# MoE with GELU: the routing maxima moved to a chunk's first expert group, the first weight term behind the third group's GELUs, and four experts ahead of the last attention transposes

## The edit

On VectorE `route_top` of the next chunk goes from group 1 to group 0 and `route_weights` from group 2 to group 1. On ScalarE `weight_high` goes from behind the fourth group's GELUs to behind the third's, ahead of `out_centre`; `weight_mid` ahead of the fourth group's GELUs; and `weight_copy` ahead of `rows_high`. On TensorE `rows_T` of the chunk after next goes from ahead of the fourth group's `second` to behind it and behind `weights8_T`. In chunk 0 two more experts and their weights are issued ahead of the last attention transposes, the copy of these and their product follow the second group's GELUs, and the residual and norm of the attention's last chunk come later on VectorE and GpSimd.

```diff
--- before.py
+++ after.py
@@ -932,9 +932,9 @@
                 if back:
                     out_scale(c - 1)
 
+            gelu_step(0, False, True, True)
             out_rows(CHUNKS - 1)
             out_norm(CHUNKS - 1)
-            gelu_step(0, False, True, True)
             for i in range(0, CHUNKS - 3):
                 gelu_step(i + 1, True, True, True)
             gelu_step(CHUNKS - 2, True, True, False)
@@ -1517,13 +1517,17 @@
                 pe.wait_ge(mT_ready, 2)
                 weights_of(0, 0, 0)
                 weights_of(0, 0, 1)
+                router(1, 1)
+                hidden_of(0, 0, 2)
+                hidden_of(0, 0, 3)
+                weights_of(0, 0, 2)
+                weights_of(0, 0, 3)
                 weights_T(CHUNKS - 1, 3, last_T_ps, 0)
-                router(1, 1)
                 values_out(CHUNKS - 1, 3)
 
             def gelu_step(c, par, back, front, more):
                 for g in range(GROUPS1):
-                    if back or g > 0:
+                    if back or g > 1:
                         for e in (2 * g, 2 * g + 1):
                             hidden_of(c, par, e)
                         if g == 0:
@@ -1532,10 +1536,6 @@
                             weights_of(c, par, e)
                     if g == 0 and front and back:
                         router(c + 1, 1 - par)
-                    if g == 3 and more:
-                        if not back:
-                            pe.wait_ge(o_read, CHUNKS)
-                        rows_T(c + 2)
                     if g > 0:
                         if g == 1:
                             offsets(c, par)
@@ -1544,6 +1544,10 @@
                         second(c - 1, 1 - par, GROUPS1 - 1)
                     if g == 3 and front:
                         weights8_T(c + 1)
+                    if g == 3 and more:
+                        if not back:
+                            pe.wait_ge(o_read, CHUNKS)
+                        rows_T(c + 2)
 
             first_group()
             gelu_step(0, 0, False, True, True)
@@ -1929,26 +1933,28 @@
 
             def gelu_step(c, par, back, front, more):
                 for g in range(GROUPS1):
+                    if g == 3 and front:
+                        weight_mid(c + 1)
                     after(act, sec_done, c * GROUPS1 + (g - 1))
                     for e in (2 * g, 2 * g + 1):
                         act.wait_ge(h1_done, c * EXPERTS1 + (e + 1))
                         go(hid[e % 4], mlp_ps[e % 2][:], ACT.Gelu, bias=e1_b[:, e:e + 1]).then_inc(h1_ready, 1)
                         if e == 0 and not back:
                             weight_copy(0, 0)
-                    if g == 0 and not back:
+                    if g == 1 and not back:
                         copy_pT(CHUNKS - 1, 3, values_ps=last_T_ps)
                     if g == 0 and more:
                         rows_centre(c + 2)
-                    if g == 2 and back:
-                        out_centre(c - 1)
+                    if g == 2:
+                        if front:
+                            weight_high(c + 1)
+                        if back:
+                            out_centre(c - 1)
                     if g == 3:
                         if front:
-                            weight_high(c + 1)
-                            weight_mid(c + 1)
+                            weight_copy(c + 1, 1 - par)
                         if more:
                             rows_high(c + 2, par)
-                        if front:
-                            weight_copy(c + 1, 1 - par)
 
             gelu_step(0, 0, False, True, True)
             for i in range(0, CHUNKS // 2 - 2):
@@ -2568,21 +2574,22 @@
                 for g in range(GROUPS1):
                     for e in (2 * g, 2 * g + 1):
                         weigh(c, e)
-                    if g == 0 and not back:
-                        take_out(CHUNKS - 1)
-                    if g == 0 and more:
-                        rows_sum(c + 2)
+                    if g == 0:
+                        if c == 1:
+                            out_var(CHUNKS - 1)
+                        if more:
+                            rows_sum(c + 2)
+                        if front:
+                            route_top(c + 1)
                     if g == 1:
-                        if not back:
-                            out_var(CHUNKS - 1)
                         if back:
                             moe_sum(c - 1, 1 - par)
                         if more:
                             rows_var(c + 2)
                         if front:
-                            route_top(c + 1)
-                    if g == 2 and front:
-                        route_weights(c + 1)
+                            route_weights(c + 1)
+                        if not back:
+                            take_out(CHUNKS - 1)
                     if g == 3:
                         if back:
                             moe_var(c - 1)
```

## The program it belongs to

```python
# x: (64, 64, 64) -> 4096 tokens of width D = 64; E = 8 experts, K = 2, hidden H = 128
xn = (x - mean(x)) * rsqrt(var(x) + EPS) * gamma + beta
logits = xn @ Wr + br                              # router, 8 per token
top_vals, top_idx = top_k(logits, 2)
w_full = one_hot(top_idx) weighted with softmax(top_vals)
y = 0
for e in range(8):                                 # dense: every expert for every token
    h = gelu(xn @ W1[e] + b1[e], approximate=False)
    y += (h @ W2[e] + b2[e]) * w_full[:, e]
out = layernorm(x + y)
```

## The kernel as it stood

| what | us |
|---|---|
| median of three runs | 2204.06 |
| profiled execution, its own time | 2199.65 |
| its span | 2197.9 |
| first GELU of chunks 0, 1, 2, 3, 4 starts at | 2068.87, 2089.20, 2103.72, 2119.69, 2134.29 |
| granted TensorE clock, 2103 to 2118 | 0.94 |
| PE, DVE, ACT, POOL busy in these 15 us | 13.47, 11.20, 9.63, 6.04 |
| `route_weights` (DVE), alone in chunk 0, from 2082.29 to 2083.78 | 1.49 |
| `weight_high`, `weight_mid`, `weight_copy`, `rows_high` (ACT) | 0.23, 0.23, 0.59, 0.58 |
| `out_centre` (ACT), from 2096.83 to the next GELU at 2098.49 | 1.66 |
| `out_rows` chain on POOL in chunk 0 starts, `rows_scale(2)` ends | 2074.79, 2084.93 |

### One profiled run, no edit

The page is one execution under the profiler, slowest core; times in us unless marked ns, Lnnn a source line. Parts: engine busy times, 40 slices in busy tenths (PEclk is TensorE's granted clock), DMA queues, the critical chain, the costliest instruction groups (busy, mean ns, idle before and its releaser), DMA issues.

```text
span 2197.9 us, 49848 instructions
## 1 busy us (share of the span) xinstructions
PE 2096.2 (95%) x19120; PEld 1616.3 (74%) x19120; DVE 1490.7 (68%) x2523; ACT 1250.1 (57%) x2701; POOL 477.4 (22%) x806
## 2 busy tenths in 40 slices
PE   6999999999999999999999999999998899999797
PEld 4777777777777777777777777776555567877665
DVE  4666667666667666666766666776666668888465
ACT  2555555555555555555555555554565449999765
POOL 3100000100000010000001001101666626566533
PEclk9999999999999999999999999999999969999899
DMA  3000000000000000000000000000000000000000
GB/s 105 4 2 3 3 3 3 2 4 2 4 4 2 3 3 4 3 2 4 2 3 3 4 3 2 2 1 1 1 2 1 1 2 4 4 3 4 2 9 14
DMA packets 58225, 12.44 MB, mean 6 GB/s; under 512 B 55183, under 2 KB 56911, under 8 KB 57807
## 3 DMA queue, kind: packets, MB, share of 16 engines
q1 hardware_dynamic: 58063, 10.15, 2.7%
HBM read 9.09 MB, written 1.05 MB: 5 GB/s over the span
## 4 chain that ended last, share of the span: by engine, by line
PE 78%; issue 9%; POOL 6%; ACT 4%; DVE 3%; SPq 0%; DMA 0%; POOLq 0%; DVEq 0%; ACTq 0%
PE bank L985 21%; PE bank L978 15%; PE bank L980 15%; PE bank L970 7%; PE bank L962 2%; PE bank L1281 2%; PE bank L1374 2%; POOL p_sc L752 2%; PE bank L1333 2%; PE bank L1388 2%; PE bank L1375 1%; PE bank L1170 1%; PE bank L1292 1%; PE bank L1320 1%; PE bank L1276 1%
## 5 line engine op out<-in xcount | busy, mean ns | idle before, releaser
L2046 DVE SCALAR_TENSOR_TENSOR prod_bd<-bank,neg_b,abar 128x450 f32<-128x450 f32 x684 | 468.5, 685 | 437.9 <-PE bank L985 425.9
L1567 ACT ACTIVATE ah_sb<-bank 128x450 f32<-128x450 f32 x684 | 373.8, 546 | 629.5 <-PE bank L980 629.3
L985 PE MATMUL bank<-ah_sb,w_s 128*128 128x450 f32 x1368 | 627.6, 540 | 0.0
L978 PEld LDWEIGHTS bank<-mix,h_sb 128*128 128x128 f32 x2736 | 465.0, 189 | 192.4 <-issue 177.9
L978 PE MATMUL bank<-mix,h_sb 128*128 128x150 f32 x2736 | 580.1, 293 | 0.7 <-ACT h_sb L1563 0.7
L980 PE MATMUL bank<-mix,h_sb 97*128 97x150 f32 x2736 | 573.6, 290 | 0.0
L1563 ACT ACTIVATE h_sb<-bank 128x512 f32<-128x512 f32 (+1 forms) x684 | 406.4, 595 | 65.0 <-PE bank L970 38.7
L980 PEld LDWEIGHTS bank<-mix,h_sb 97*128 97x128 f32 x2736 | 435.4, 190 | 0.0
L970 PE MATMUL bank<-w_hl,y_hl 128*128 128x512 f32 (+1 forms) x684 | 423.3, 620 | 7.2 <-DVE y_hl L2038 7.2
L2055 DVE TENSOR_REDUCE sT<-prod_bd 128x900 f32 (+1 forms) x342 | 372.7, 1090 | 40.6 <-DVE prod_bd L2046 16.2
L600 POOL COPY pT<-p_sc 75x144 f32<-75x144 f32 x172 | 52.0, 330 | 1029.4 <-PE bank L962 1023.2
(11 more groups left out here) (377 smaller groups left out, 2640.4 us busy)
## 6 DMA issues: line engine op xcount, KB each, us to landing
p_sc<-in_x_dram SPq DMA_DIRECT2D x42, 56.2 KB, 2.0
p_sc<-in_x_dram SPq DMA_DIRECT2D x44, 28.1 KB, 2.4
lat_w<-in_lat_w_dram SPq DMA_DIRECT2D x1, 1024.0 KB, 5.1
vw<-in_q_w_dram SPq DMA_DIRECT2D x1, 1024.0 KB, 5.6
out_dram<-hN SPq DMA_DIRECT2D x8, 128.0 KB, 2.0
rows<-in_rows_dram SPq DMA_DIRECT2D x1, 516.0 KB, 3.3
pT<-in_w_blocks_dram SPq DMA_DIRECT2D x1, 512.0 KB
vw<-in_e_w_dram SPq DMA_DIRECT2D x1, 512.0 KB, 5.0
```

The source lines that it names most:

```text
L978: nc.tensor.matmul(ah_ps[pair][:, at:at + 2 * V], h0_sb[:, k % 2, 0, chans], mix[:, 0], start=(q == 0), stop=False, skip_group_check=True)
L985: nc.tensor.matmul(z_ps[pair][:, 0:PAIR_V], w1_s[:], ah_sb[:, pair, :], start=True, stop=True).then_inc(z_done, 1)
L1567: nc.scalar.activation(ah_sb[:, pair, :], ah_ps[pair][:, 0:PAIR_V], ACT.Copy).then_inc(ah_ready, 1)
L2046: vec.scalar_tensor_tensor(prod[:, k % 2, pair].rearrange("p (j v) -> p j v", v=V), z_ps[pair][:, 0:PAIR_V].rearrange("p (j v) -> p j v", ...
```

## Expected

The prediction took TensorE, stalled once per chunk, to bound the MoE chunks, and afterwards the loop through ScalarE and VectorE. Gains of 5.5 (chunks), 2 (clock dips) and 1 (chunk 0) sum to 8.5 us: 2195.5 us, range 2189 to 2202.

## Measured

Run time went down by 0.71%.

The changed kernel takes 2186.39 us (median of four runs, 2183.47 to 2189.69) against 2202.19 us before in the same comparison. The ratio is 0.9929 with a 95% interval of 0.9909 to 0.9948, so it is faster by 0.5 to 0.9%. The profiled execution took 2185.8 us, its span 2184.0 against 2197.9.

What follows compares the result with a forecast made beforehand.

Steps and rivals of the forecast that it cites:

- The second product goes ahead of the row transposes and the row scaling no longer waits for the first weight term; so the stall goes: In the MoE chunks, scaled rows should be ready when TensorE reaches them, removing its 1.25 us wait, 6.3 us in five chunks.
- 1.1 us for each of five chunks, 5.5 in all: Gain forecast per MoE chunk from 14.52 us, with the ScalarE and VectorE loop at 13.14 us and TensorE at about 13.3.
- The bound of 13.14 us for the loop through ScalarE and VectorE: Summed time round a chunk's loop from first GELU to the next, about 1.4 us under 14.52, expected to limit the chunk.
- TensorE's bound of 13.3 us: Time TensorE was said to need per chunk without its wait for the scaled rows, about 13.3 us.
- 2 of 2.9 us of clock dips: Half-clock stretches after TensorE's idle time, two chunks 1.45 us longer each; 2 us of the 2.9 were counted as gain.
- About 1 us in chunk 0: Net gain from starting GELUs earlier: 2.27 us of idle time goes, a new wait of some 2.3 us comes.
- the predicted new stall before the last attention product: In chunk 0 TensorE waits some 2.3 us for the copy behind the second group's GELUs.
- Nothing for chunk 6: The forecast sum has no term for chunk 6, only five chunks, clock dips and chunk 0.
- The way to the other side, a loop stretched by the routing weights beside GpSimd: ScalarE's wait makes the loop 14.5 us or more, chunks win nothing, chunk 0 pays: about 2207 us; no chance of its own.

## Afterwards

### Why the prediction was too small

The direction and the stage were right: TensorE's stall ahead of the row transposes goes, and the clock dips with it. The forecast was 2195.5 us, 8.5 us less than 2204.06, with a range down to 2189; the kernel took 2186.39 us, and its profile shows 13.9 us less.

Part of the distance is scatter of the runs. The 2204.06 us is the median of three; a fourth run took 2200.32, and the same kernel has a median of 2200.27 over 20 runs on another chip. The effect that the profiles show in the changed part, 12.6 us (summed up below), would give 2191.5 us from 2204.06 and 2187.7 from 2200.27. Two things in the prediction failed all the same: what takes the stall away, and the size of the gain in each chunk.

The main cause of the outcome is the call that moved VectorE's routing maxima from a chunk's second group to its first. In GpSimd's queue the power that is raised from the gap between the maxima (1.01 us) stands ahead of the row scaling. Before, in chunk 2, the row variance was ready at 2110.91 but its scaling began only at 2112.79, as the power ended. After, the power is done before the variance is there, and the scaling starts 0.19 us behind it. With this call alone moved the kernel took 2187.0 us against 2200.27 before, ratio 0.994 (0.9918 to 0.9962), and its five steady chunks took 64.15 us against 76.09 before and 64.58 in the whole change. With VectorE's routing calls put back and all the rest kept, the kernel took 2220.11 us, ratio 1.0074 (1.0053 to 1.0095).

Point by point:

- *The second product goes ahead of the row transposes and the row scaling no longer waits for the first weight term; so the stall goes.* This step failed: the effect came, neither cause brought it. In GpSimd's queue the scaling already stood ahead of all work on the weight terms. And with TensorE's order alone changed, the stall only moved to the weight terms (1.83 us in place of 1.25, chunks of 15.33 us) and the kernel stayed at 2200.61 us against 2200.27. With the maxima alone moved and TensorE's old order kept, the stall shrank to 0.19 us. The prediction read who released the wait, the scaled rows, but not what had held that engine up before it.
- *1.1 us for each of five chunks, 5.5 in all.* This is the term that was mis-sized most. A chunk without a dip fell from 14.52 to 12.85 us, 1.67 each, about 8.3 in all; chunk 1, at 13.15 us, gave 0.3 of this back. Both bounds behind the 1.1 were too high. The bound of 13.14 us for the loop through ScalarE and VectorE (first GELU, row variance, routing weights, weight terms, last GELUs, copies, next first GELU) added the durations of neighbouring ScalarE instructions, but each starts before the one ahead has ended: in the changed kernel the weight copy (0.59 us) starts at 2111.99, the row copy (0.59 us) at 2112.48 and the GELU at 2112.96, 0.97 us where the sum had 1.17; the second weight term is 0.12 us ahead of the GELUs, not 0.23; and some 0.2 us more overlap at the GELUs, the first term and the centring. That takes about 0.5 us off; with 4.29 us from first to third GELU in place of 4.09 it gives 12.85, the measured chunk. (The 3.02 us that were taken to the end of the row variance end at the start of the next instruction; to its end it is 3.10.) TensorE's bound of 13.3 us was 14.52 less the named wait of 1.25, but the fourth group lost 2.06 us: its last spread weights had also waited for VectorE, and from the transposes to the next product it was 0.58 us after the stall and is 0.36 us now. Of the 2.06 us, 0.39 came back ahead of the router.
- *2 of 2.9 us of clock dips.* The dips in the five chunks were 3.49 us and all of it went: the granted clock is 1.00 in the five chunks after. With TensorE's idle time filled by matmuls whose result nobody reads, and nothing else changed, the same chunks took 72.56 in place of 76.09 us at a granted clock of 1.00. Two dips of 1.45 us had been counted, from the distance of first GELUs; between first matmuls they are 1.52 us each, and the 0.44 us that a dip of chunk 0 costs in chunk 1's first group (3.87 us in place of 3.43) was left out. For the 0.9 us that it let stay the prediction named no row.
- *About 1 us in chunk 0.* It was 0.61 us in the profile. The idle time ahead of the transposes went and the predicted new stall before the last attention product came, 2.61 us; behind it the granted clock was 0.50 for some 6 us, a cost that the sum didn't have. No run changed this part by itself; chunk 0 took between 18.7 and 21.3 us over all kernels profiled, so its worth is open, and the move of the maxima alone shows that the gain in the chunks doesn't need it.
- *Nothing for chunk 6.* It took 0.52 us less. The early maxima don't do this: alone they leave it at 12.94 us against 12.92. Which of the other moves does is open.
- *The way to the other side, a loop stretched by the routing weights beside GpSimd.* It didn't come: in chunk 3 the routing weights took 1.44 us, where before they took 2.23 in chunk 2, beside the row scaling. With the routing calls put back it did come: ScalarE waited 4.66 us for them and a chunk took 17.3 us or more.

In the sum: 8.3 less 0.3 for the chunks, 3.5 for the dips, 0.6 for chunk 0 and 0.5 for chunk 6, 12.6 us, where 8.5 were forecast. Another 1.2 us of the profile's 13.9 lie ahead of the changed code and differ from execution to execution. With the maxima alone moved, chunks 1 to 5 take 11.9 us less, against 11.5 in the whole change, dips included.

### What to carry to other kernels

When an engine waits for a product of another, look at what stood ahead of that product in the other's queue, and whether its input had been ready long before: here 1.88 us lay between the variance and its scaling, and one call moved on a third engine removed them. When bounding a loop, take start to start of the instructions in the trace, not the sum of their durations, and take the stage's length from a stretch without a stall rather than subtracting the one named wait.

### What was not expected of the hardware

The stall's length alone doesn't tell whether the clock falls. Before, stalls of 1.25 us were followed by half of 2.4 GHz in every second chunk (granted 0.58 from 2115.6 to 2119.5 in chunk 2, 1.00 from 2101 to 2104 in chunk 1); with TensorE's order alone changed, stalls of 1.83 us a chunk left the granted clock at 1.00 in chunks 2 to 5.

VectorE's small operations on two SBUF tensors are held up beside one GpSimd operation and not beside another. Timelines of the kernel before (chunk 1) and after (chunk 3):

```profile
2099.77 1.19 POOL L794 TENSOR_TENSOR x<-sc,gi_rstd 128x256 f32<-128x256 f32 x2
2099.83 0.57 DVE L2390 TENSOR_TENSOR w_diff<-w_first,w_second 128x4 f32<-128x4 f32 x1
```

```profile
2120.86 1.07 POOL L790 TENSOR_TENSOR gi_rstd<-gi_var,half_neg 128x4 f32<-128x4 f32 x1
2120.87 0.16 DVE L2396 TENSOR_TENSOR w_diff<-w_first,w_second 128x4 f32<-128x4 f32 x1
```

The same subtraction took 0.57 us beside the row scaling, until the first half of it ended, and 0.16 us within the power of 1.07 us. Chunks 1 to 5 agree: 0.57 us in each before, 0.16 to 0.20 after. The Trainium skill, in SBUF — State Buffer, section SBUF: two separate sides, says that such a VectorE operation and a GpSimd one that reads SBUF exclude each other for a whole instruction. The first pair agrees with that, the second doesn't: there the VectorE operation came and went while the power was running.
